# A softmax stage with fp32 row-maximum codes, one reciprocal for each pair of units, separate row sums, and later transposes

### What does this kernel compute?

```python
def fq_floor(x):
    s = _pot_scale(x)            # exp2(ceil(log2(max|x| / 127)))
    return clip(floor(x / s), -128, 127) * s

dots = einsum('bhnd,bhmd->bhnm', q, k) * temp      # 8 x 16 x 256 x 256
dots = fq_floor(dots)
attn = softmax(dots, axis=-1)
attn = fq_floor(attn)
out = einsum('bhnm,bhmd->bhnd', attn, v)
```

### What does the change do?

The rounded row maxima stay fp32 instead of int16 (rounded by adding and subtracting 1.5 x 2^23). The reciprocals of both units of a group are taken by one instruction, and their scaling by FINE by another, so GpSimd is released for both units at once. ScalarE writes each row sum to a place of its own among 256 columns, at an address computed at run time, and one reduction after the last group replaces the running minimum. A wait on the exponentials is put ahead of the first codes. VectorE's loop over groups is unrolled. On the queue of the DMAs the transpose of group grp - 2, not grp, follows the staging copy of group grp + 4.

```diff
--- before.py
+++ after.py
@@ -54,6 +54,9 @@
 
 
 FINE = 2.0 ** 14
+
+
+WHOLE = 1.5 * 2.0 ** 23
 
 
 def head_of(g, pos):
@@ -196,14 +199,13 @@
         r2 = sb("r2", [B, 1, D])
         xw_T = sb("xw_T", [P, 2, D])
         mask = sb("mask", [P, D])
-        sum_run = sb("sum_run", [P, 2, 4])
-        row_code = sb("row_code", [P, 2, 8], I16)
+        row_code = sb("row_code", [P, 2, 8])
         fine_c = sb("fine_c", [P, 4])
-        row_inv = sb("row_inv", [P, 4, 4])
+        row_inv = sb("row_inv", [P, 2, 8])
         r_now = sb("r_now", [P, 4, 4])
         row_max = sb("row_max", [P, 2, 8])
         neg_max = sb("neg_max", [P, 4, 4])
-        row_sum = sb("row_sum", [P, 4, 4])
+        row_sums = sb("row_sums", [P, B * GROUPS * 8])
         stats = at(199, [TILES, 6], F32)
         mv = at(199.5, [TILES, 2], F32)
         sd = sb("sd", [P, TILES])
@@ -317,10 +319,11 @@
             sp.wait_ge(sem("xbv_rows"), 1)
             sp.dma_start(bv_dram, xbv_rows).then_inc(sem("xm_saved"), 16)
             sp.wait_ge(sem("xm_saved"), 32)
-            for grp in range(B * GROUPS - 2):
+            for grp in range(B * GROUPS):
                 if grp + STAGES < B * GROUPS:
                     stage_group("codes", grp + STAGES, grp % STAGES)
-                transpose_group(grp)
+                if grp >= 2:
+                    transpose_group(grp - 2)
 
             sp.wait_ge(sem("dots_codes_unit"), B * DOT_UNITS + 2 * STAGES)
             sp.dma_start(w_out_f, w_out.rearrange("(j p) d -> p j d", p=P)).then_inc(sem("w_late"), 16)
@@ -887,7 +890,7 @@
                     for pos in range(4):
                         ins = sc.activation(e_ring[:, u % 4, pos], y_ring[:, u % 4, pos], ACT.Exp,
                                             scale=scale_reg, bias=neg_max[:, u % 4, pos:pos + 1],
-                                            accum_out=row_sum[:, u % 4, pos:pos + 1])
+                                            accum_out=row_sums[:, bass.ds(unit * 4 + pos, 1)])
                     ins.then_inc(sem("exp_done"), 1)
 
 
@@ -1261,72 +1264,55 @@
                 if heads[-1] == 3:
                     ins.then_inc(sem("y_ready_u"), 1)
 
-            def fold_sums(grp, half):
+            def row_reciprocal(grp, half):
 
                 dve.wait_ge(sem("exp_done"), 2 * grp + 6)
-                dve.wait_ge(sem("sum_folded"), grp + 1)
-                ve.tensor_tensor(sum_run[:], sum_run[:], row_sum[:, 2 * half:2 * half + 2], ALU.min)\
-                    .then_inc(sem("sum_folded"), 1)
-
-            def row_reciprocal(unit, k):
-
-                dve.wait_ge(sem("exp_done"), unit + 5)
-                ve.reciprocal(row_inv[:, k], row_sum[:, k]).then_inc(sem("row_inv"), 1)
-
-            def row_scale(unit, k):
-
-                dve.wait_ge(sem("row_inv"), unit + 1)
-                ts(r_now[:, k], row_inv[:, k], FINE, None, ALU.mult).then_inc(sem("row_scale"), 1)
+                ve.reciprocal(row_inv[:, half], row_sums[:, 8 * grp:8 * grp + 8]).then_inc(sem("row_inv"), 1)
+
+            def row_scale(grp, half):
+
+                dve.wait_ge(sem("row_inv"), grp + 1)
+                ts(r_now[:, 2 * half:2 * half + 2].rearrange("p u h -> p (u h)"), row_inv[:, half], FINE, None,
+                   ALU.mult).then_inc(sem("row_scale"), 2)
 
             def step(grp, half, new, old):
 
-                other = 2 * (1 - half)
-                if old:
-                    row_reciprocal(2 * grp - 2, other)
                 dve.wait_ge(sem("y_ready_u"), 2 * grp + 6)
                 if new:
                     dve.wait_ge(sem("dots_codes_unit"), 2 * grp + 4 + 2 * STAGES)
-                ts(row_code[:, half], row_max[:, half], 1.0, None, ALU.mult).then_inc(sem("row_code"), 1)
+                ts(row_code[:, half], row_max[:, half], WHOLE, -WHOLE, ALU.add, ALU.add).then_inc(sem("row_code"), 1)
                 if new:
-
+                    if old:
+                        dve.wait_ge(sem("exp_done"), 2 * grp + 3)
                     codes(2 * grp + 2, 1 - half, 0, (0,))
                 dve.wait_ge(sem("row_code"), grp + 1)
                 ts(neg_max[:, 2 * half:2 * half + 2].rearrange("p u h -> p (u h)"), row_code[:, half],
                    col("ns_dots"), None, ALU.mult).then_inc(sem("neg_max"), 1)
-                if old:
-                    row_scale(2 * grp - 2, other)
                 if new:
                     codes(2 * grp + 2, 1 - half, 0, (1, 2, 3))
                 if old:
-                    row_reciprocal(2 * grp - 1, other + 1)
+                    row_reciprocal(grp - 1, 1 - half)
                 if new:
-
-                    codes(2 * grp + 3, 1 - half, 1, (0, 1))
+                    codes(2 * grp + 3, 1 - half, 1, (0,))
                 if old:
-                    row_scale(2 * grp - 1, other + 1)
-                    fold_sums(grp - 1, 1 - half)
+                    row_scale(grp - 1, 1 - half)
                 if new:
-                    codes(2 * grp + 3, 1 - half, 1, (2, 3))
+                    codes(2 * grp + 3, 1 - half, 1, (1, 2, 3))
 
             groups = B * GROUPS
-            ve.memset(sum_run[:], 3.0e38).then_inc(sem("sum_folded"), 1)
             dve.wait_ge(sem("dots_codes_unit"), 2 + 2 * STAGES)
             for k in range(2):
                 codes(k, 0, k, (0, 1, 2, 3))
             step(0, 0, True, False)
-            with dve.Fori(0, groups // 2 - 1) as i:
-                for k in range(2):
-                    step(i * 2 + 1 + k, 1 - k, True, True)
+            for grp in range(1, groups - 1):
+                step(grp, grp % 2, True, True)
             step(groups - 1, 1, False, True)
-            for k in range(2):
-                row_reciprocal(2 * groups - 2 + k, 2 + k)
-            for k in range(2):
-                row_scale(2 * groups - 2 + k, 2 + k)
-            fold_sums(groups - 1, 1)
-
-
-            dve.wait_ge(sem("sum_folded"), groups + 1)
-            link(ve.tensor_reduce(col("m"), sum_run[:].rearrange("p u h -> p (u h)"), AX.X, ALU.min))
+            row_reciprocal(groups - 1, 1)
+            row_scale(groups - 1, 1)
+
+
+            dve.wait_ge(sem("exp_done"), B * DOT_UNITS + 4)
+            link(ve.tensor_reduce(col("m"), row_sums[:], AX.X, ALU.min))
             link(ve.reciprocal(col("m"), col("m")))
             link(ts(col("m"), col("m"), GROW, None, ALU.mult))
             across(col("m"), 1, diag, 0, col("x"))
```

### Where does the old version spend its time?

How to read it: one execution, slowest core, us unless ns; L and a number is a source line. 1 busy time by engine, 2 the same in 40 slices (tenths; PEclk the granted TensorE clock), 3 DMA queues, 4 the chain that set the end, 5 groups by cost and what they waited for, 6 DMA issues and landing times.

```text
span 489.4 us, 7119 instructions
## 1 busy us (share of the span) xinstructions
PE 240.0 (49%) x1538; PEld 108.3 (22%) x1546; DVE 423.3 (86%) x1415; ACT 341.4 (70%) x765; POOL 153.3 (31%) x324
## 2 busy tenths in 40 slices
PE   0096667988667763122222222207999528305031
PEld 0081123433212211011111111102333425202021
DVE  0898997497989998999999999969896986987967
ACT  1018993588899991999999999983677735636233
POOL 4700000200100000688888888881000003530010
PEclk9998996699955555555555555557999775557557
DMA  8500000000044432288888888876000400000002
GB/s 275 128 0 1 0 0 0 1 23 21 22 186 177 172 129 109 66 190 184 184 187 188 187 188 187 188 150 140 2 1 1 146 1 1 0 1 1 0 0 86
DMA packets 84207, 43.13 MB, mean 88 GB/s; under 512 B 69063, under 2 KB 74455, under 8 KB 84058
## 3 DMA queue, kind: packets, MB, share of 16 engines
q1 hardware_dynamic: 82090, 42.16, 33.2%
q10 hardware_dynamic: 2096, 0.73, 0.7%
HBM read 7.75 MB, written 1.58 MB: 19 GB/s over the span
## 4 chain that ended last, share of the span: by engine, by line
DVE 55%; PE 26%; issue 10%; ACT 5%; DMA 2%; DVEq 1%; ACTq 0%
PE ps L476 25%; DVE mem L1258 12%; DVE d_max L1013 8%; DVE mem L1010 6%; DVE mem L1449 2%; DVE row_max L1258 2%; DMA gbc<-in_L_attn_ln_beta 2%; DVE m L1586 2%; DVE m L1587 2%; DVE mem L1164 2%; DVE neg_max L1009 1%; ACT mem L888 1%; DVE r_now L1009 1%; ACT mem L854 1%; DVE row_code L1009 1%
## 5 line engine op out<-in xcount | busy, mean ns | idle before, releaser
L476 PE MATMUL ps<-mem 64*128 64x256 bf16 (+5 forms) x1181 | 176.0, 356 | 133.5 <-DMA mem<-mem 81.3
L888 ACT ACTIVATE mem<-mem,neg_max 128x256 f32<-128x256 int16 x256 | 126.3, 494 | 13.6 <-DVE neg_max L1009 9.7
L476 PEld LDWEIGHTS ps<-mem 64*128 64x128 bf16 (+4 forms) x1188 | 71.3, 122 | 234.4 <-issue 146.1
L1258 DVE CUSTOM_DVE_ANT_0 mem<-ps,fold,c 128x256 int16<-128x256 f32 x256 | 111.3, 471 | 0.0
L434 POOL TENSOR_SCALAR mem<-mem,r_now 128x256 int16<-128x256 f32 x176 | 80.9, 478 | 81.4 <-DVE r_now L1009 81.4
L1164 DVE TENSOR_TENSOR mem<-mem 128x1024 bf16<-128x1024 bf16 x84 | 54.4, 690 | 3.5 <-ACT mem L835 3.5
L835 ACT ACTIVATE mem<-ps,c 128x1024 bf16<-128x1024 f32 x48 | 48.3, 1291 | 1.6 <-PE ps L476 1.6
L888 ACT ACTIVATION_READ_ACCUMULATOR mem<-mem,neg_max 128x1 f32 x256 | 47.7, 186 | 0.0
L854 ACT ACTIVATE mem<-ps,c 128x1024 int16<-128x1024 f32 x32 | 36.3, 1210 | 13.9 <-PE ps L476 13.8
L434 POOL TENSOR_SCALAR bv_fine<-mem,r_now 128x256 int16<-128x256 f32 x80 | 36.8, 478 | 5.0 <-DVE r_now L1009 5.0
L1013 DVE TENSOR_REDUCE d_max<-ps 128x1024 f32 (+1 forms) x34 | 38.0, 1127 | 0.0
(11 more groups left out here) (202 smaller groups left out, 371.5 us busy)
## 6 DMA issues: line engine op xcount, KB each, us to landing
mem<-mem SPq DMA_DIRECT2D x64, 256.0 KB, 2.4
mem<-in_L_attn_w_qkv SPq DMA_DIRECT2D x1, 1536.0 KB, 9.4
mem<-in_x SPq DMA_DIRECT2D x1, 1024.0 KB, 5.5
out<-mem SPq DMA_DIRECT2D x4, 256.0 KB, 2.2
mem<-in_x ACTq DMA_DIRECT2D x1, 512.0 KB, 5.5
mem<-in_x SPq DMA_DIRECT2D x1, 512.0 KB, 4.8
xattn_matrix<-mem SPq DMA_DIRECT2D x1, 512.0 KB
mem<-in_L_attn_w_out SPq DMA_DIRECT2D x1, 512.0 KB, 5.0
```

The costliest lines, as they stand in the source:

```text
L476: return te.matmul(o_, l_, r_, start=start, stop=stop)
L888: ins = sc.activation(e_ring[:, u % 4, pos], y_ring[:, u % 4, pos], ACT.Exp, scale=scale_reg, bias=neg_max[:, u % 4, pos:pos + 1], accum_o ...
L1258: ins = ve.tensor_tensor_reduce(y_ring[:, slot, pos], ps[:, 2 * slot + pos // 2, (pos % 2) * N:(pos % 2 + 1) * N], shift, col("g_dots"), - ...
```

### What were the times without the change?

| what | value |
|---|---|
| median of 3 runs | 493.25 us |
| the profiled execution: its own time, its span | 491.34 us, 489.4 us |
| softmax stage (first exponential to the last) | about 195.5 to 328.5 us |
| VectorE busy over the span | 423.3 us (86%) |
| ScalarE busy | 341.4 us (70%) |
| TensorE busy | 240.0 us (49%) |
| GpSimd busy | 153.3 us (31%) |
| 200 to 260 us: VectorE, ScalarE, GpSimd busy of 60 us | 59.50, 58.19, 52.70 us |
| 200 to 260 us: granted TensorE clock | 0.50 of full speed |

### What did the forecast say?

VectorE's instruction stream was taken to bound the softmax stage, 32 groups of 4.18 us. Saving 0.23 x 31 = 7.1 us gave 486 us; about a third taken back for row_code's possible wait gave 488.5 us, range 484.5 to 495.5.

### What happened to the run time?

The edit saved 1.7% of the run time.

The changed kernel takes 484.41 us (median of 4 runs, 483.4 to 484.77); the kernel before, run beside it, 492.47 us. The ratio is 0.9831, 95% interval 0.9801 to 0.986: 6.9 to 9.8 us less. The profiled executions differ by 6.9 us (491.34 and 484.40 us), their spans by 6.7 us (489.4 and 482.7).

What follows compares the result with a forecast made beforehand.

Steps and rivals of the forecast that it cites:

- VectorE sets the pace, and ScalarE is the next limit: Softmax stage: VectorE, never idle, takes 4.18 us a group, 3.95 after the change; ScalarE's eight exponentials also need 3.95 us.
- At most 7.1 us can be won: Softmax stage: 0.23 us less VectorE work a group, times 31, wins at most 7.1 us, giving 486 us.
- A third of it is taken back because row_code too will wait for GpSimd: VectorE's row_code, now fp32, may wait for GpSimd's instruction end: 0 to 0.2 us more a group, giving 488.5 us.
- Each removed instruction is worth its slot, 0.08 us: VectorE, each group: dropping one reciprocal, one r_now and the fold saves about 0.23 us, estimated at the same price each.
- The unrolled loop was put at nothing: VectorE's loop over groups in the softmax stage: the prediction gave no gain or cost for unrolling it.
- The later transposes move no wait that VectorE sees: DMA queue: putting the transposes later was said to change no wait of VectorE; no time was counted for it.
- The fp32 row codes: VectorE's row_code: fp32 small instructions seem to wait for a GpSimd instruction's end, so row_code may: 0 to 0.2 us a group.
- Run-time addresses might slow ScalarE: ScalarE's row sums: run-time addresses could do as much harm as the feared waits, 5.3 us slower, 498.5 us; slower 0.18.

### Why was the prediction right or wrong?

The main cause of the measured 8 us (ratio 0.9831, interval 0.9801 to 0.986): VectorE needed 4.18 us for each of the 32 groups of the softmax stage, and now needs no more than ScalarE, whose eight exponentials take 3.93 us. ScalarE ran without a gap from 195.7 to 321.5 us, 256 x 0.49 us. From the start of its first exponential to the start of its last were 132.4 us before (195.5 to 327.9) and 125.3 us after (195.7 to 321.0), 7.1 us less, and the spans differ by 6.7 us. The 125.3 us came again with int16 row codes, with the running minimum put back, and in the kernel before with only the running minimum gone, the loop unrolled and the transposes later: three other instruction streams of VectorE, one length, which is ScalarE's. VectorE came down to it by what it no longer issues, by the unrolled loop, and because its wait for GpSimd did not grow with the longer run of GpSimd: 0.21 us in neg_max before, 0.17 us in row_code after.

- **VectorE sets the pace, and ScalarE is the next limit.** Right. The kernel after is bound by ScalarE, 60.00 us busy of 60.
- **At most 7.1 us can be won.** The next limit was right: 7.1 us between the first exponential and the last. That three slots of 0.08 us over 31 groups also made 7.1 us was luck, by the points below. The forecast was counted from 493.25 us, and the kernel before took 492.47 beside the changed one; 7.1 us less than that is 485.4, and 7.1 lies within the interval of the measured gain (6.9 to 9.8 us).
- **A third of it is taken back because row_code too will wait for GpSimd.** This step failed. It added 2.4 us, from 486.1 to the forecast of 488.5, and the measured 484.41 fell just below the lower bound of 484.5, by less than the runs of the kernel differ (483.4 to 484.77). row_code did begin to wait (0.17 us without, 0.34 with), but neg_max stopped in the same move (0.44 to 0.23 us). I added a new wait to the old one; the sum of both fell by 0.04 us a group. The runs show about one wait a group that goes from one instruction to the next: with GpSimd's work cut to a quarter in the kernel before, row_code had it (0.30 us); with VectorE's loop unrolled there, r_now had it (0.46 us). And the wait costs nothing where VectorE has slack: with the running minimum put back into the changed kernel, row_code lasted 0.26 us instead of 0.34 and the kernel took 484.87 us.
- **Each removed instruction is worth its slot, 0.08 us.** Wrong as a rule, though the sum came out right, since ScalarE capped it. With the loop unrolled and the transposes later, the kernel before took 490.48 us with the running minimum and 486.36 without it, 4.1 us by the two times for a slot that promised 2.5; in the changed kernel the same instruction was worth nothing that can be told from noise (484.87 against 484.41). Nor has each instruction a slot: from the start of the last read of a row maximum to that of row_code are 0.11 us in the unrolled kernel with a reciprocal between them (243.42 to 243.53) and 0.11 us in the changed one without (244.74 to 244.85).
- **The unrolled loop was put at nothing.** It was worth something: with the transposes later, the stage took 132.4 us looped and 130.9 unrolled, as row_code came 0.11 us behind the last row maximum and not 0.20. What it is worth inside the changed kernel was not run.
- **The later transposes move no wait that VectorE sees.** Wrong. Alone they win nothing (ratio 1.0014), but the changed kernel with the old order took 497.3 us, ratio 1.0102, worse than no change at all. One r_now for two units ends GpSimd's group 1.7 us later; the staging copy queued behind the transpose then lands too late, since the dots had only 1.2 us to spare. I had read "VectorE is never idle" as room, and not looked at how much.
- **The fp32 row codes.** The forecast feared that they would make row_code wait. They do not matter. Alone they gave a ratio of 0.9998; the changed kernel with int16 ones took 485.65 us, ratio 0.9869, an interval that overlaps. The changed kernel's wait was there with either format (0.34 and 0.35 us).
- **Run-time addresses might slow ScalarE.** They did not: 492 ns in the median, before and after.

The wait was read rightly off two durations ahead of the run: neg_max took 0.23 us while GpSimd was idle and 0.44 us when it ran, ending within 0.02 us of GpSimd's instruction. The Trainium skill, page "SBUF — State Buffer", section "Who interferes with whom", says that `tensor_scalar` can enter a mode that takes the port pair shared by VectorE and GpSimd, and that the later of the two is blocked for the whole of the other's instruction. The traces agree: every wait named here ends within 0.04 us of the end of a GpSimd instruction (neg_max 240.99 and 240.97 us, row_code in the changed kernel 241.27 and 241.23, row_code 243.16 and 243.13 with GpSimd's work cut, r_now 244.61 and 244.59 with the loop unrolled).

That it is the port pair and not something else that the two engines share was not tested. That taking the wait away wholly in the changed kernel would win nothing is inferred from ScalarE's full row, not tried.

### What carries over to other kernels?

A small instruction whose duration doubles while another engine runs may be waiting inside its duration, as here, where the profile booked the wait as busy; compare its shortest and median durations, and its end with the other engine's. Such a wait is set by phase: removing 0.08 us of work a group won nothing in one kernel here and 4.1 us, where 2.5 were promised, in another. Cap the sum by the next engine's floor and do not add up slots. When two units are released by one instruction, ask what is queued behind their result, and measure the slack of that queue (ready at, wanted at) before calling it harmless.

### What did the runs show of the hardware?

- VectorE's small `tensor_scalar` of 128 x 8 waited for a running GpSimd instruction with int16 in, int16 out and fp32 throughout (0.44, 0.35, 0.34 us, against 0.17 to 0.23). The reciprocals of 128 x 4 and 128 x 8 did not (0.17 and 0.20 us) while GpSimd ran.
- The wait ends at the end of one GpSimd instruction, also within a back-to-back run: after the third of eight in the changed kernel.
- GpSimd's instruction on 64 of 256 columns took 0.29 us a piece (1.18 for four) against 0.46 (1.84): a quarter of the work in 64% of the time.
- In the looped kernel row_code started 0.20 us after the last read of a row maximum (and the reciprocal beside it), in the unrolled one 0.11 us.
